# Unread TensorE products in the first attention of a two-layer post-norm kernel

## The diff under test

A helper `warm` issues products of 128 columns by 512 into bank 7, which nothing reads. Four of them, on a tile of ones that VectorE sets at the start, run after the first projections; three follow the scores in each of the steps -2 to 7; later two follow the scores at the fourth and fifth step of each eight, and at the sixth where no value projection stands there. From step 18 on, a wait for the copy of the group's output goes before them.

```diff
+            def warm(a, c, count):
+                for _ in range(count):
+                    pe.matmul(PS[:, 7, :], a, c, start=True, stop=True)
+
             for use in A.first:
                 project(use)
+            pe.wait_ge(ones, 1)
+            warm(M.warm[:, 0:P], M.warm[:], 4)
             for n in range(-A.LEAD, END + 8):
                 if 0 <= n - A.TURN < N:
                     turn(n - A.TURN)
                 if n + A.LEAD < N:
                     scores(n + A.LEAD)
+                    g = (n + A.LEAD) // 8
+                    q, k = stack(M.Qs, g, 0)[:, 0:P], stack(M.Ks, g, 0)
+                    if n < 8:
+                        warm(q, k, 3)
+                    elif n % 8 in (3, 4) or n % 8 == 5 and n not in A.extra:
+                        if n >= 18:
+                            pe.wait_ge(o_out, (n - 18) // 8 + 1)
+                        warm(q, k, 2)
                 piece = A.product(n)
...
             link = Links(dve, own)
+            nc.vector.memset(M.warm, 1.0).then_inc(ones, 1)
             low(("qk", 0))
...
+            M.warm = M.turned[:, 0, 0, 0, 0:S // 2].bitcast(F16)
```

More of the change, by code:

```diff
@@ L125, in attention0 @@
     with ctx:
+        ones = sem("ones")
         w_first = sem("w_first")
```

## What the kernel has to compute

```python
q = (x @ Wq).reshape(B, T, 2 * H, D).transpose(0, 2, 1, 3) * scaling
k, v = jnp.split(x @ Wkv, 2, axis=-1)
...
dots = jnp.einsum('bhqd,bhkd->bhqk', q, k)
attn_w = softmax(dots, axis=-1).reshape(B, H, 2, T, T)
attn_w = attn_w[:, :, 0] - lam * attn_w[:, :, 1]
attn = jnp.einsum('bhqk,bhkd->bhqd', attn_w, v)
...  # rms norm per head, then @ Wout
x = layernorm(x + attention0(x)); x = layernorm(x + ffn0(x))
x = layernorm(x + attention1(x)); x = layernorm(x + experts(x))
```

## The kernel as it stood

| | |
|---|---|
| median of 3 executions | 884.88 us (884.35 to 894.24) |
| profiled execution, its own time | 882.78 us |
| span of its trace | 880.8 us |
| mean granted TensorE clock | 0.933 |
| PE busy | 734.8 us (83%) |
| DVE busy | 760.4 us (86%) |
| ACT busy | 668.3 us (76%) |

### Profiler output for the unedited kernel

One profiled execution on the slowest core, in us unless ns is written; L12 is line 12 of the kernel. 1 busy time (PEld: TensorE's weight loads), 2 busy tenths in 40 slices (PEclk: granted clock), 3 DMA queues, 4 the chain that ended last, 5 costly groups with the idle time before them and its releaser, 6 DMA issues. The chain is left out here.

```text
span 880.8 us, 14779 instructions
## 1 busy us (share of the span) xinstructions
PE 734.8 (83%) x5026; PEld 346.4 (39%) x5026; DVE 760.4 (86%) x1493; ACT 668.3 (76%) x1418; POOL 179.5 (20%) x206
## 2 busy tenths in 40 slices
PE   6789989988887889632369999999989999999995
PEld 2333333333333333212233121111247666766664
DVE  5999999999999886477777999999658899899986
ACT  3898999899999635623156888888868878878884
POOL 0000000000000000000009617000024545545563
PEclk9799999899999899955579999999999999999998
DMA  4111111111131050170001001000000000000000
GB/s 161 46 63 37 36 53 56 37 36 41 68 91 57 1 155 1 38 251 0 1 12 61 2 1 37 28 11 1 2 1 2 2 1 15 1 2 13 1 14 13
DMA packets 34090, 31.92 MB, mean 36 GB/s; under 512 B 4896, under 2 KB 29728, under 8 KB 34016
## 3 DMA queue, kind: packets, MB, share of 16 engines
q1 hardware_dynamic: 33872, 30.85, 10.8%
q10 hardware_dynamic: 144, 0.13, 0.1%
HBM read 14.13 MB, written 1.05 MB: 17 GB/s over the span
## 5 line engine op out<-in xcount | busy, mean ns | idle before, releaser
L373 DVE TENSOR_REDUCE neg_max<-PS 128x2 f32<-128x1024 f32 x128 | 155.8, 1217 | 4.8 <-PE PS L231 4.7
L892 DVE TENSOR_REDUCE neg_max<-PS 128x2 f32<-128x1024 f32 x128 | 149.5, 1220 | 8.3 <-PE PS L687 7.0
L1809 POOL CAST exp_ring<-exp_ring 128x512 f16<-128x512 f32 x144 | 116.4, 809 | 188.0 <-ACT exp_ring L1788 187.6
L832 ACT ACTIVATE exp_ring<-PS 128x512 f32<-128x512 f32 x256 | 137.4, 601 | 18.5 <-PE PS L727 18.3
L1902 DVE TENSOR_TENSOR exp_ring<-exp_ring 128x512 f16<-128x512 f32 x144 | 105.1, 747 | 13.2 <-POOL exp_ring L1809 5.6
L1729 PE MATMUL PS<-w_high,exp_ring 128*128 128x128 f16 x576 | 103.9, 219 | 12.0 <-DVE exp_ring L1902 11.3
L1783 ACT ACTIVATE exp_ring<-PS 128x512 f32<-128x512 f32 x144 | 85.8, 596 | 32.7 <-PE PS L1717 28.1
L240 PE MATMUL PS<-ident,exp_ring 128*128 128x128 f32 x512 | 84.8, 290 | 25.1 <-ACT turned L315 24.6
L1732 PE MATMUL PS<-w_high,exp_ring 128*128 128x128 f16 x576 | 103.7, 219 | 0.0
L1731 PE MATMUL PS<-w_low,exp_ring 128*128 128x128 f16 x576 | 103.7, 219 | 0.0
L305 ACT ACTIVATE exp_ring<-PS,neg_max 128x512 f32<-128x512 f32 x128 | 90.8, 709 | 13.2 <-DVE neg_max L373 11.3
(11 more groups left out here) (305 smaller groups left out, 1330.3 us busy)
## 6 DMA issues: line engine op xcount, KB each, us to landing
q_stack<-qk_parts SPq DMA_DIRECT2D x57, 128.0 KB, 2.3
k_stack<-qk_parts SPq DMA_DIRECT2D x57, 128.0 KB, 2.3
qk_parts<-in_piwT SPq DMA_DIRECT2D x1, 2048.0 KB, 9.1
w_stage<-in_fcT SPq DMA_DIRECT2D x8, 256.0 KB, 4.6
w_stage<-in_prT SPq DMA_DIRECT2D x8, 256.0 KB, 4.0
x_transposed<-in_xT SPq DMA_DIRECT2D x4, 256.0 KB, 4.8
V<-in_patT SPq DMA_DIRECT2D x1, 512.0 KB, 4.9
spread<-in_spread SPq DMA_DIRECT2D x1, 512.0 KB, 5.7
```

What stands on the lines that cost most here:

```text
L373: nc.vector.tensor_reduce(M.nm0[:, n % 4, :], PS[:, bank:bank + 2, :], AX.X, ALU.max, negate=True)\
L832: nc.scalar.activation(M.Pr[:, n % RING, :], PS[:, 4 + n % 3, :], ACT.Exp, scale=A.scale).then_inc(exp_done, 1)
L892: nc.vector.tensor_reduce(cols, PS[:, bank:bank + 2, :], AX.X, ALU.max, negate=True).then_inc(freed, 1)
L1809: nc.gpsimd.tensor_copy(M.hh[n % A.Q], M.sq[n % A.SB]).then_inc(hi_done, 1)
```

## On the chip

Run time went down by 1.0%.

The changed kernel takes 879.25 us (median of 20 executions) against 887.24 us for the kernel before (20 executions, the three of the table above among them). The ratio is 0.9898, with a 95% interval of 0.9872 to 0.9923: faster by 1.0%, that is 6.8 to 11.4 us of 887. That is within 2%. The profiled executions are closer: 882.78 us before, 877.98 us after, with spans of 880.8 and 875.9 us.

The account below looks back on a forecast made before the run. The prediction took VectorE as the limit, waiting for scores where TensorE's clock fell. Gains of 2.2 us (later waits), about 1.8 us (first steps) and 1 us (attention's end) sum to 5.0: 884.9 - 5.0 = 879.9, predicted 880 us, range 875 to 886.5.

Parts of the forecast that it names:

- VectorE sets the pace, and waits for scores only where the clock is low: First attention, 40 to 290 us: VectorE limits; its four waits for scores, 2.2 us in all, lie where TensorE's clock fell.
- Idle time of TensorE: Before the clock falls in 20 to 30 and 170 to 180 us: TensorE had been idle just ahead of both.
- A pair of unread products takes 0.60 us and fits into TensorE's idle time: Three steps of each eight: 3 x 0.60 = 1.80 us of pairs nearly fit 2.02 us of TensorE's idle time.
- The set-up of the tile and the added waits: Short memset while weights load; the added output-copy wait is for work the same step's scores already imply.
- The strongest way to a loss: Pairs fit only on average: scores 0.3 us late per eight, sixteen eights cost 4.8 us, ending at about 888 us.
- The first steps give 1.8 us of VectorE's 2.5 us of waits: First steps of the attention: full clock takes back about 1.8 of VectorE's 2.5 us of waits for scores.
- The later waits give 2.2 us: From 40 to 290 us: if the clock stays up, all 2.2 us of VectorE's waits for scores are taken back.
- the two later terms of the sum: After the first steps: 2.2 us from the later waits and 1 us at the end of the attention.
- The end of the attention gives 1 us: End of the attention, where the last products run: a gain of 1 us, given as an estimate.
- 880 us: Whole kernel: forecast time, 884.9 - 5.0 = 879.9 us, given as 880 us, range 875 to 886.5.
- the starting point of 884.9 us: Whole kernel before the change: the time from which the forecast gain of 5.0 us was subtracted.

## Review

### Why the prediction was right in its mechanism and short in two terms

The cause of the gain is that the unread products keep TensorE at the full clock through the first attention. With the products left out and all their waits kept, the kernel showed no gain (ratio 0.9990, 0.9955 to 1.0025) and the clock fell as before. With them, two traces have a granted clock of 1.00 up to 310 us, and the attention's last reciprocal starts at 299.29 and 299.30 us, against 305.39, 307.61 and 307.36 us in three traces of the kernel before: 7.5 us earlier on the mean (306.79 - 299.3), of the 6.8 to 11.4 us by which the kernel became faster. The Trainium skill, "TensorE: Matmul & The Clock Gate", Part 1, puts it as "the default state is throttled, and activity releases the throttle"; on the activity these traces agree: 1.00 with the unread products, falls to 0.50 without them.

- *VectorE sets the pace, and waits for scores only where the clock is low.* Right from 40 us on. Set against the kernel before, the changed one gets ahead only there or within 9 us behind, and in it VectorE waits for no scores between 40 and 290 us. Idle time of TensorE does stand ahead of the falls, as the prediction said (in the kernel before it was busy 1.07 and 1.42 us in the 2 us stretches from 76 to 80 us, and had 0.50 of the clock from 80 to 82 us), but it is not enough by itself: from 42 to 44 us TensorE was busy 0.85 us only, and the clock stayed at 1.00 up to 79 us.
- *A pair of unread products takes 0.60 us and fits into TensorE's idle time.* Right: 0.59 us, and after 40 us it delays none of VectorE's reductions of the scores. The set-up of the tile and the added waits show no cost either (the ratio of 0.9990 above is with both). The strongest way to a loss, scores late by 0.3 us in each eight, did not come about.
- *The first steps give 1.8 us of VectorE's 2.5 us of waits.* Right in size, wrong in its reason. Of the 2.5 us, 0.91 were a wait for the first scores at 15.28 us, which had waited for the copy into the stacks, before the clock had fallen at all (in a second trace of the changed kernel, at a clock of 1.00, it was 1.1 us); only the 1.56 us at 25.25 us were the clock's, and these the change took back. In the pair of traces VectorE gains 1.64 us there (0.26 behind at the first reduction, 1.38 ahead after the projection, which took 1.98 instead of 3.78 us). With only the products of the start kept, the kernel gained 3.1 us (0.4 to 5.7). On top of the later pairs the start's products show in the traces alone: with the pairs but without them the attention's last reciprocal came 1.9 us later and the end of the span 0.7 us later, but the median was 879.10 us, no worse than the 879.25 of the whole change.
- *The later waits give 2.2 us.* This is the step that failed: the term is too small. I took VectorE's waits in one trace as the loss of the kernel before. That execution had three falls of the clock after 40 us; two others had seven, with waits of 4.1 and 3.9 us. Even against the one trace the changed kernel's lead grew by 2.95 us there, as some idle time behind a fall is not listed as a wait for scores. With only the pairs of the later eights kept, the kernel gained 8.3 us (5.0 to 11.6); the two later terms of the sum came to 3.2.
- *The end of the attention gives 1 us.* Too small for that trace: 1.8 us, where a fall slowed the last products near 290 us. In the second and third trace no fall lies there, so what a fall costs has to be counted over executions.
- *880 us.* That the forecast time was so close to the measured 879.25 us is luck, two errors that cancel: the gain was set at 5.0 us where the medians differ by 8.0 and the ratio says about 9, and the starting point of 884.9 us, a median of three executions, was lower than the 887.24 us of twenty.

What remains between 7.5 us and the some 9 us of the ratio is within its interval. Behind the first attention, the clock from 460 to 500 us, in the second one, differs from execution to execution in both kernels (0.96, 0.74 and 0.79 in three traces of the kernel before, 1.00 and 0.81 in two of the changed one), and the part behind the first attention took 5.7 to 6.8 us longer in the traces where it was low. The executions fit that: 11 of 20 before took 883 to 887 us and 8 took 891 to 897, 14 of 20 after took 876 to 880 us and 4 took 883 to 885 (the other three 904 to 912), and the medians of the two shorter groups differ by 7.2 us. Whether the change makes the longer executions rarer, these counts do not settle.

### What to carry to other kernels

Where an engine that is nearly always busy waits in a few places only, look at TensorE's granted clock there, in stretches of 2 us: work that is light for a few steps can leave the next, heavy ones at half clock, though most light stretches here did not. Unread products in idle time that another engine sets cost nothing here, as they fitted in it, so read the gaps first; up to three pairs of 0.59 us fitted into gaps of 2.0 us in each eight steps. Size what falls of the clock cost from several traces, since one showed three where two others showed seven, and take the starting point from more than three executions.

### What was new about the hardware

The same program, the kernel before, had three falls of the clock after 40 us in one execution and seven in two others, and the two with seven, on different chips, had them at the same places within 2 us. The executions already differed ahead of that: the clock first fell at 18.1 us in the first and at 19.4 and 19.1 us in the other two. The Trainium skill, "TensorE: Matmul & The Clock Gate", Part 1, states that the monitor's window runs freely and that its phase at the start differs from run to run; that would allow several patterns for one program, but no run here shows the phase itself. By the granted clock in stretches of 2 us, the fall near 80 us lasted about 3.4 us and cost VectorE 0.97 us, that near 172 us about 6.8 us and 1.98 us: less than a third of its length each, as VectorE first uses up the work ahead of it (from 170 to 174 us, at 0.50 of the clock, it was still busy 1.96 of each 2 us). The low clock from 32 to 38 us cost it nothing.
